# Attention over 16 graphs: one square root for each graph, the join in one piece, and ScalarE's copies two units behind its exponentials

**Profiler page.** How to read it: one execution, slowest core, us unless ns; L and a number is a source line. 1 busy time by engine, 2 the same in 40 slices (tenths; PEclk the granted TensorE clock), 3 DMA queues, 4 the chain that set the end, 5 groups by cost and what they waited for, 6 DMA issues and landing times. The chain is left out here.

```text
span 4740.4 us, 88929 instructions
## 1 busy us (share of the span) xinstructions
PE 3822.4 (81%) x27514; PEld 2553.0 (54%) x27514; DVE 3089.1 (65%) x12822; ACT 1244.2 (26%) x4316; POOL 1301.0 (27%) x5439
## 2 busy tenths in 40 slices
PE   6549999999999999999999998999600026778887
PEld 2238888877777766666665444454300024445554
DVE  3455555555555555657777996999999962336555
ACT  1212222222222233333332221222100000126666
POOL 0015555556666666664333000000000000000000
PEclk8869999999999999999999999999855558989988
DMA  1000000000000000000000000000000000000000
GB/s 38 22 26 2 2 2 2 2 2 2 2 2 2 2 2 2 2 2 1 1 1 1 0 0 0 0 0 0 0 0 0 0 8 4 0 2 10 7 7 14
DMA packets 29914, 20.24 MB, mean 4 GB/s; under 512 B 2672, under 2 KB 28784, under 8 KB 29552
## 3 DMA queue, kind: packets, MB, share of 16 engines
q1 hardware_dynamic: 29552, 15.80, 1.1%
HBM read 11.61 MB, written 4.19 MB: 3 GB/s over the span
## 5 line engine op out<-in xcount | busy, mean ns | idle before, releaser
L317 PE MATMUL bank<-below,ones 128*128 128x320 f32 (+2 forms) x1274 | 517.7, 488 | 0.0
L203 PEld LDWEIGHTS bank<-QX,v_col 128*128 128x128 f32 x2550 | 323.0, 189 | 302.7 <-DVE QX L521 292.4
L928 PE MATMUL bank<-junk,fm 128*128 128x512 f32 x1024 | 460.3, 592 | 0.0
L203 PE MATMUL bank<-PW 128*128 128x128 f32 (+13 forms) x2978 | 437.1, 281 | 1.2 <-DVE PW L551 0.4
L203 PE MATMUL bank<-QX,v_col 128*128 128x128 f32 x2550 | 411.8, 291 | 14.2 <-DVE QX L521 3.5
L203 PEld LDWEIGHTS bank<-PW 128*128 128x128 f32 x2978 | 381.7, 190 | 48.9 <-DVE PW L551 44.3
L203 PE MATMUL bank<-sc,ones 128*128 128x128 f32 x1532 | 330.9, 298 | 37.4 <-ACT arena L276 26.5
L2026 PE MATMUL bank<-stats,ones 128*128 128x1 f32 x2 | 0.6, 348 | 444.7 <-DVE stats L1334 444.7
L347 PE MATMUL bank<-X,arena 128*2 128x128 f32 x7392 | 320.3, 273 | 14.0 <-DVE PW L447 5.5
L928 PEld LDWEIGHTS bank<-junk,fm 128*128 128x128 f32 x1024 | 194.6, 190 | 244.9 <-issue 244.9
L495 DVE RECIPROCAL sc<-bank 128x1 f32<-128x1 f32 x372 | 62.7, 169 | 370.3 <-PE bank L203 370.3
(11 more groups left out here) (486 smaller groups left out, 8636.2 us busy)
## 6 DMA issues: line engine op xcount, KB each, us to landing
xs<-in_x SPq DMA_DIRECT2D x32, 256.0 KB, 3.0
out_dram<-arena SPq DMA_DIRECT2D x16, 256.0 KB, 2.3
adj<-in_adj SPq DMA_DIRECT2D x1, 1024.0 KB, 5.8
junk<-in_level_masks SPq DMA_DIRECT2D x1, 896.0 KB, 4.3
arena<-in_L_gnn_alpha_train SPq DMA_DIRECT2D x1, 256.0 KB, 2.7
arena<-in_L_gnn_b SPq DMA_DIRECT2D x4, 64.0 KB, 5.3
arena<-in_L_gnn_W SPq DMA_DIRECT2D x1, 192.0 KB, 2.4
w1raw<-in_L_gnn_W SPq DMA_DIRECT2D x1, 128.0 KB, 4.9
```

Of the source, the lines that this page charges most:

```text
L203: return e.matmul(o, weights, m, **kw)
L317: e.matmul(bank[7][:, 0:width], ones[:, :], below[:, 0, 0:width], start=True, stop=True)
L928: mm = e.matmul(bank[4 + k][:, :], hN[:, k, t, :], BT[:, t, :], start=False, stop=(t == T - 1))
```

**Timings so far.**

| what | us |
|---|---|
| median of 3 runs (4742.43 to 4747.68) | 4743.92 |
| the profiled execution's own time | 4743.13 |
| its span in the trace | 4740.4 |
| TensorE matmul busy | 3822.4 (81%) |
| VectorE busy | 3089.1 (65%) |
| ScalarE busy | 1244.2 (26%) |

**Task.**

```python
qkv = h @ W                                   # (512, 384)
q, k, v = heads(qkv)
mask = where(adj == 0, -inf, 0)
scores = q @ k.T / sqrt(32) + mask            # 512 x 512 for each head
attn = softmax(scores, axis=-1)
out = concat_heads(attn @ v)
x = layernorm(x + out)                        # over the 128 features
```

**Patch.** ScalarE takes a square root for each graph (before: two graphs' values in one instruction, in every second graph), after unit 7 instead of unit 10. Its copies of turned blocks come two units behind the exponential instead of one, and the copies of features, queries and keys stand at units 6, 8 and 10 instead of 7, 9 and 11. On VectorE the division, the sum with the input and the statistics stand together after unit 5 (before: units 4, 5 and 6); the sum goes to a buffer of its own and the wait for the output's DMA moves to the last step. That step follows at unit 9 of every graph (before: units 12 and 13 of every second). The values' copy goes from unit 14 to 13. `norm_scalar` is a helper of the earlier layers: it waits for the variances and takes their square roots.

```diff
--- before.py
+++ after.py
@@ -1776,33 +1776,31 @@
                 e.wait_ge(f_pv, HEADS * (b + 1) * T + 2 * HEADS)
                 e.activation(oT, pv[:, :], ACT.Copy).then_inc(f_oc, 1)
 
-            def roots(b):
-
-                e.wait_ge(f_ve, b + 2)
-                e.activation(lve[:, :, 1, :], lve[:, :, 0, :], ACT.Sqrt).then_inc(f_sq, 2)
-
             def body(b, u, first, last):
                 for n in range(UNITS):
                     prob(b, u, n)
-                    if n and not by_vector(n - 1):
-                        turned(b, n - 1)
+                    if n == 0 and not first:
+                        turned(b - 1, UNITS - 2)
+                    if n >= 2 and not by_vector(n - 2):
+                        turned(b, n - 2)
                     if n == 2 and not first:
                         o_copy(b - 1)
-                    if n == 10 and u == 0 and not first:
-                        roots(b - 2)
-                    if n == 7 and not last:
+                    if n == 7 and not first:
+                        norm_scalar(e, f_ve, f_sq, b - 1, 0)
+                    if n == 6 and not last:
                         x_copy(b + 1)
-                    if n == 9 and not last:
+                    if n == 8 and not last:
                         q_copy(b + 1, 1 - u)
-                    if n == 11 and not last:
+                    if n == 10 and not last:
                         k_copy(b + 1, 1 - u)
 
             x_copy(0)
             q_copy(0, 0)
             k_copy(0, 0)
             batches(e, body)
+            turned(B - 1, UNITS - 2)
             o_copy(B - 1)
-            roots(B - 2)
+            norm_scalar(e, f_ve, f_sq, B - 1, 0)
 
         def l3_vector(e):
             for first, k in ((f_r, TWO), (f_sc, RING), (f_pt, RING), (f_done, MORE)):
@@ -1830,7 +1828,7 @@
                 e.wait_ge(f_pv, HEADS * (b * T + n // HEADS + 1))
                 e.tensor_copy(turned_to(n), tbank[n % 2][:, :].rearrange("p (j i) -> p j i", j=T)).then_inc(f_ptc[n % 2], 1)
 
-            def divide(b, u):
+            def join(b, u):
 
                 e.wait_ge(f_p, (b + 1) * UNITS + RING)
                 e.reciprocal(rs[u], sm[u]).then_inc(f_rs, 1)
@@ -1840,34 +1838,28 @@
                                 misc[:, :].rearrange("p (a d) -> p a d", d=HD),
                                 rs[u].rearrange("p t h -> p (t h)").unsqueeze(2).to_broadcast([P, T * HEADS, HD]),
                                 ALU.mult).then_inc(f_o, 1)
-
-            def join(b, u):
-
-                e.wait_ge(f_out[u], (b - u) * (16 // 2) + MORE)
                 e.wait_ge(f_o, b + 1 + MORE)
-                e.tensor_tensor(fin[:, u, :, :], res[:, 0, :, :], xa[:, u, :, :], ALU.add).then_inc(f_r, 1)
-
-            def moments(b, u):
-
+                e.tensor_tensor(res[:, 1, :, :], res[:, 0, :, :], xa[:, u, :, :], ALU.add).then_inc(f_r, 1)
                 e.wait_ge(f_r, b + 1 + TWO)
-                st = Steps(e, f_n, b * 3 - u)
+                st = Steps(e, f_n, b * 3)
                 for t in range(T):
-                    ins_ = e.bn_stats(lbs[:, u, t, :], fin[:, u, t, :])
+                    ins_ = e.bn_stats(lbs[:, 0, t, :], res[:, 1, t, :])
                 st(ins_)
                 settle(e)
                 for t in range(T):
-                    ins_ = e.bn_aggr(lmv[:, u, t, :], lbs[:, u, t, :])
+                    ins_ = e.bn_aggr(lmv[:, 0, t, :], lbs[:, 0, t, :])
                 st(ins_)
-                e.tensor_scalar(lve[:, u, 0, :], lmv[:, u, :, 1], EPS, None, ALU.add).then_inc(f_ve, 1)
+                e.tensor_scalar(lve[:, 0, 0, :], lmv[:, 0, :, 1], EPS, None, ALU.add).then_inc(f_ve, 1)
 
             def leave(b, u):
 
-                if u == 0:
-                    e.wait_ge(f_sq, b + 2)
-                    e.reciprocal(lve[:, :, 2, :], lve[:, :, 1, :]).then_inc(f_n, 2)
-                    e.wait_ge(f_n, b * 3 + 6)
+                e.wait_ge(f_sq, b + 1)
+                e.reciprocal(lve[:, 0, 2, :], lve[:, 0, 1, :]).then_inc(f_n, 1)
+                e.wait_ge(f_n, b * 3 + 3)
+
+                e.wait_ge(f_out[u], (b - u) * (16 // 2) + MORE)
                 for t in range(T):
-                    ins_ = e.tensor_scalar(fin[:, u, t, :], fin[:, u, t, :], lmv[:, u, t, 0:1], lve[:, u, 2, t:t + 1],
+                    ins_ = e.tensor_scalar(fin[:, u, t, :], res[:, 1, t, :], lmv[:, 0, t, 0:1], lve[:, 0, 2, t:t + 1],
                                            ALU.subtract, ALU.mult)
                 ins_.then_inc(f_done, 1)
 
@@ -1878,26 +1870,17 @@
                         turned(b, n - 2)
                     if n == 1 and not first:
                         turned(b - 1, UNITS - 1)
-                    if n == 4 and not first:
-                        divide(b - 1, 1 - u)
                     if n == 5 and not first:
                         join(b - 1, 1 - u)
-                    if n == 6 and not first:
-                        moments(b - 1, 1 - u)
-                    if n == 12 and u == 0 and not first:
-                        leave(b - 2, 0)
-                    if n == 13 and u == 0 and not first:
-                        leave(b - 1, 1)
-                    if n == 14 and not last:
+                    if n == 9 and not first:
+                        leave(b - 1, 1 - u)
+                    if n == 13 and not last:
                         v_copy(b + 1, 1 - u)
 
             v_copy(0, 0)
             batches(e, body)
             turned(B - 1, UNITS - 1)
-            divide(B - 1, 1)
             join(B - 1, 1)
-            moments(B - 1, 1)
-            leave(B - 2, 0)
             leave(B - 1, 1)
 
         NW = 9
```

**Predicted.** TensorE was taken as the limit in the last stage, with its stops and the clock drop after them deciding the end. Terms +28 - 20 - 10 - 16 = -18 us gave 4726 us, range 4698 to 4758.

**After the run.** Run time stayed within half a per cent, down by 0.44%.

The changed kernel took 4725.74 us (median of 6 runs, 4721.44 to 4732.12), the kernel before 4745.94 us on the same chips: ratio 0.9956, 95% interval 0.9944 to 0.9968, or 20.2 us less. The profiled execution spans 4722.8 us against 4740.4 us.

What follows compares the result with a forecast made beforehand.

Steps and rivals of the forecast that it cites:

- TensorE's waits for ScalarE's copies go: Attention stage: with the next graph's features and keys copied one unit earlier, TensorE's 20.3 us of waits nearly vanish, -20 us.
- the start of each graph, the join in one piece: At each graph's start: division moved behind maximum 5 frees TensorE's scores; 1.0 us counted, with its slow clock, -16 us.
- the 8 existing root sets get cheaper behind the new order: ScalarE in the attention stage: with copies earlier, the eight existing root sets cost 1.3 us less each, -10 us.
- 8 more root sets, in the changed kernel: ScalarE at unit 7: a second root set per pair, partly hidden, adds 3.5 us a graph, +28 us.
- The way to the slower side: Attention stage: roots cost 4.8 us each, joined piece stops TensorE as before, 4762 us; slower by over 0.2%: chance 0.22.

**Why the prediction was right, and where its terms were not.**

The main cause of the measured -20.2 us is ScalarE's new order: the copies of turned rows two units behind the exponentials, and those of features, queries and keys a unit earlier. Alone it took the kernel from 4743.86 to 4703.51 us, -40.4 us; taken out of the changed kernel, it left 4749.96 us, slower than before. The rest of the change, a root set for each graph (a square root on ScalarE with a table load ahead of it and one behind it) and the join in one piece, gives some 20 us of that back. Which half of the new order does it, the turned rows or the other three copies, was not tested.

**The predicted time, 4726 us, was met by luck: errors of its terms cancelled.** Four more kernels price each term: the square root left out of the kernel before (4707.40 us), of the one with the new order alone (4692.49 us) and of the changed one (4686.87 us), beside the new order alone with its roots (4703.51 us). Each ran beside the kernel before, and the third column takes the differences of their changes against it; in brackets stand those of the bare medians.

| term of the prediction | said, us | measured, us |
|---|---|---|
| TensorE's waits for ScalarE's copies go (new order, no roots in either) | -20 | -17.9 (-14.9) |
| the start of each graph, the join in one piece (no roots in either) | -16 | -2.6 (-5.6) |
| the 8 existing root sets get cheaper behind the new order | -10 | -22.4 (-25.4) |
| 8 more root sets, in the changed kernel | +28 | +22.7 (+27.9) |
| sum | -18 | -20.2 (-18.1) |

The change of each kernel has an interval of 6 to 8 us either way, so the first and the last term can't be told from what was said; the second was too large and the third too small, by some 10 to 15 us each. The split also depends on the order in which the parts are put in, as the terms act on each other.

- *TensorE's waits for the copies of features and keys vanish, -20 us.* Right in the trace: 11.8 and 8.5 us became 0.7 and 0.7 us. The route was another than the sum's: with the order alone, roots in both, TensorE's idle time in the attention stage fell by only 10.7 us, since part of the wait came back ahead of the turns (14.6 to 21.8 us), while its busy time for the same 3904 matmuls fell by 26.4 us, 21.2 us of it by less time at the low clock. So over half of the 37.0 us that the stage lost came through the clock.
- *The existing root sets get cheaper by 1.3 us each, -10 us, and an added one costs 3.5 us, +28 us.* The direction held, the first size did not. 8 sets cost 36.5 us in the kernel before (4.6 us each) and 11 to 14 us behind the new order (1.4 to 1.8 us each), twice the cut that was said. 16 sets in the changed kernel cost 37 to 39 us, so the 8 more come to 23 to 28 us. The unit at which the set stands, which the prediction gave as a part of the reason, did not matter: with the set moved back from unit 7 to unit 10 the kernel took 4727.32 us.
- *The start of each graph: the division behind maximum 5 frees the scores, -16 us.* This is the step whose mechanism failed. VectorE's idle time before the division did go, from 51.8 us over the stage to 3.1 us. But TensorE's wait ahead of the scores was 24.5 us before and 23.2 us after, 1.47 and 1.43 us at one graph's start: the piece of division, sum and statistics ahead of maximum 6 took the place of VectorE's wait. Without roots the join in one piece is worth nothing that the intervals show (4692.49 us without it and 4686.87 us with it). With 16 root sets it is worth 15 to 19 us (4740.90 us with it apart again), 6.3 us of it idle time and 7.6 us busy time, in single profiles. That gain is no part of this term: it lies in what the added roots cost, and with the join apart they cost 38.8 us instead of 23 to 28.
- *The way to the slower side,* each root at its full old price of 4.8 us and no gain at the graph's start, came half: the joined piece does stop TensorE as long as the early division did, but the 16 sets cost 2.4 us each. Most of the 4.8 was not the wait itself, which was 1.95 us at a root set before, and 1.75 us at the same unit in the changed form.

The 4.8 us was read from graphs of 34.80 us with roots and 30.00 us without. In the same trace two of six graphs with roots took 31.6 us, with the same instructions at a granted clock of 0.94 to 0.95 instead of 0.85 to 0.86: the 3.16 us between 34.80 and 31.64 is all TensorE's busy time (30.34 against 27.18). So the price of a root set had two sizes before the change, and the clock went with them.

What the stage pays for a stop of TensorE is two things, and they behave differently. The idle part of a root set is steady, 1.1 to 1.4 us a set in four kernels. The busy part is not: 19.3 us for 8 sets in the kernel before, 3.2 us for 8 behind the new order, 27.2 us for 16 in the changed kernel, and the low clock went with it (21.2, 2.7 and 26.0 us by the granted clock). In the kernel with the order alone most graphs with roots ran at a granted clock of 1.00 in 28.99 us and their neighbours without roots at 0.92 to 0.95 in 28.74 to 28.76 us: the stop at the root brought no slow stretch, and the slow stretch behind the graph's start stood in the other graph. But one of its six graphs with roots took 33.29 us at 0.86. The granted clock took its two levels here, four scores in 1.13 us at 2.4 GHz and 2.07 us at 1.2 GHz, and it fell behind waits of 1.4 to 2 us, but not behind each: in that one kernel the wait at the root, 1.74 us in one graph and 1.75 us in the other, was followed by the eight 128x128 matmuls of the values in 1.06 us and in 1.92 us. The Trainium skill ("TensorE: Matmul & The Clock Gate", "What's actually happening") says the clock is a gate that idling closes and activity opens, so that the same instructions run at one of two rates; the traces agree in the two levels. A count of waits alone can't give the price of a root set here. Which of the waits will be followed by a slow stretch was not settled; neither was why the join in one piece helps only with many root sets.

**What to carry to other kernels.**

When an engine must copy what another has just made, put its next independent work first and the copy a step later, and put copies that start the next round's chain ahead of the work TensorE does last before it needs them: here the two together, alone in the kernel, gave 0.8%. Test the parts of a compound change apart: here the root set for each graph, with what moved along with it, gave nearly all of that back (38.8 of 40.4 us), and the join in one piece, worth nothing clear by itself, then took 15 to 19 us off. A forecast that lands on the time doesn't show that its terms are right. And split a stage into TensorE's idle time and its busy time for the same matmuls before pricing a wait: in the kernel before, 8 root sets brought 11 us of waits and 19.3 us of slower matmuls.

**What was not expected of the hardware.**

- Of the 37.0 us that the new order alone took off the stage, 26.4 us is the same 3904 matmuls taking less time; the mean granted clock went from 0.90 to 0.93.
- In one execution of one kernel, a wait of 1.75 us ahead of the same matmuls was followed by the low clock in one graph, and a wait of 1.74 us by the full clock in another.
- Leaving out 7 of 16 root sets, with 14 table loads of 1.28 us, gained 6 to 10 us; leaving out the other 9 gained 29 to 31 us more.
- A switch to the square root and back took 2.81 us on ScalarE, from 4452.60 to the next exponential at 4455.41: twice 1.28 us of load, 0.20 us of root, and 0.05 us of gaps. The Trainium skill ("ScalarE: Activation LUTs", "What ACT_TABLE_LOAD costs") gives 1283 ns for a load, as here, and about 2.66 us for a switch with a drain. By that figure the pair would take 5.3 us, an estimate; the measured 2.81 us decides.
